# The down product of the first mixture's dense layer: one f32 product in place of three f16 ones

**Profiler page.** One profiled execution on the slowest core, in us unless ns is written; L12 is line 12 of the kernel. 1 busy time (PEld: TensorE's weight loads), 2 busy tenths in 40 slices (PEclk: granted clock), 3 DMA queues, 4 the chain that ended last, 5 costly groups with the idle time before them and its releaser, 6 DMA issues.

```text
span 1099.3 us, 20318 instructions
## 1 busy us (share of the span) xinstructions
PE 935.6 (85%) x6720; PEld 570.2 (52%) x6720; DVE 751.9 (68%) x1961; ACT 479.2 (44%) x1056; POOL 261.4 (24%) x230
## 2 busy tenths in 40 slices
PE   6979795886887999999998768888989898877785
PEld 3656554663654788888864423323333243345554
DVE  6474969689698666666654585796667857464666
ACT  4364552343424434444433213455665667622222
POOL 0313624142303244443320010100010011114453
PEclk9989997996988999999999986799989897788998
DMA  9461020015165111111108582513180054243231
GB/s 296 161 208 42 1 78 1 20 39 168 43 215 192 54 51 50 50 50 50 50 31 212 103 196 30 97 30 69 49 112 35 2 148 121 78 154 92 82 95 34
DMA packets 70386, 98.67 MB, mean 90 GB/s; under 512 B 8812, under 2 KB 57199, under 8 KB 67984
## 3 DMA queue, kind: packets, MB, share of 16 engines
q1 hardware_dynamic: 60144, 61.67, 20.8%
q0 software_dynamic: 10144, 35.69, 11.9%
HBM read 71.04 MB, written 27.15 MB: 89 GB/s over the span
## 4 chain that ended last, share of the span: by engine, by line
PE 51%; DVE 30%; DMA 5%; ACT 5%; issue 4%; another core or an unknown queue 2%; SPq 0%; POOL 0%; POOLq 0%; ACTq 0%; DVEq 0%
PE pb L1047 10%; PE pb L1067 7%; DVE MX L2052 5%; PE pb L1159 4%; PE pb L1068 3%; DMA QS<-qd 3%; PE pb L810 3%; PE pb L846 3%; PE pb L833 3%; PE pb L1137 2%; PE pb L1183 2%; PE pb L889 2%; PE pb L879 2%; ACT EX L1477 2%
## 5 line engine op out<-in xcount | busy, mean ns | idle before, releaser
L1415 ACT ACTIVATE m<-pb,b1m 128x128 f32<-128x128 f32 x404 | 114.9, 368 | 175.2 <-PE pb L1047 147.7
L2052 DVE TENSOR_REDUCE MX<-pb 128x1 f32<-128x512 f32 x256 | 158.3, 681 | 42.8 <-PE pb L1137 42.5
L1477 ACT ACTIVATE EX<-pb 128x512 f32<-128x512 f32 x256 | 136.9, 599 | 113.2 <-PE pb L1183 112.2
L1047 PE MATMUL pb<-xt,w1h 128*128 128x128 f16 x1616 | 158.2, 222 | 5.0 <-issue 4.0
L1067 PE MATMUL pb<-w,mh 128*128 x404 | 149.6, 379 | 11.8 <-DVE ml L1949 11.3
L1047 PEld LDWEIGHTS pb<-xt,w1h 128*128 x1616 | 121.2, 99 | 42.7 <-issue 7.1
L1047 PE MATMUL pb<-xt,w1l 128*128 128x128 f16 x808 | 113.4, 221 | 1.4 <-issue 1.4
L1068 PE MATMUL pb<-w,ml 128*128 x404 | 110.1, 272 | 0.1
L804 PE MATMUL pb<-identh 128*128 128x512 f16 x373 | 94.8, 407 | 12.6 <-DVE identh L1586 6.7
L1137 PE MATMUL pb<-KS,QS 48*128 48x512 f32 x256 | 69.1, 524 | 21.8 <-DVE MX L2052 11.5
L1159 PE MATMUL pb<-EX,VA 128*32 128x512 f32 x512 | 83.9, 719 | 1.1 <-ACT OS L1273 1.0
(11 more groups left out here) (324 smaller groups left out, 1603.2 us busy)
## 6 DMA issues: line engine op xcount, KB each, us to landing
SR<-in_w1m SPq DMA_DIRECT2D x20, 512.0 KB, 5.1
SR<-in_w2m SPq DMA_DIRECT2D x12, 512.0 KB, 5.2
KS<-kd SPq DMA_DIRECT2D x48, 128.0 KB, 5.6
QS<-qd POOLq DMA_DIRECT2D x18, 256.0 KB, 10.2
kd<-KHL POOLq DMA_DIRECT2D x8, 512.0 KB, 5.8
vd<-VAB POOLq DMA_DIRECT2D x4, 1024.0 KB, 4.3
rows<-HL POOLq DMA_DIRECT2D x8, 512.0 KB, 4.0
GB<-outs SPq DMA_DIRECT2D x8, 512.0 KB, 7.3
```

What stands on the lines that cost most here:

```text
L1047: ins = pe.matmul(k.ap[:, h4 * TOK:(h4 + 1) * TOK], wt[:, bass.ds(regs[j], 128)], M.xt[j % 2][:, xc, :], start=i == 0, stop=i == 5)
L1415: ins = act.activation(M.m32[x % 2][:, h4, :], k.ap[:, h4 * TOK:(h4 + 1) * TOK], M.func, bias=M.b1[:, bass.ds(reg + 4 * g + h4, 1)], scale ...
L1477: act.activation(EX[m % len(EX)][:, i, :], k.ap, ACT.Exp, scale=0.25).then_inc(k.out, 1)
L2052: v.tensor_reduce(mx[:, t, 2 * s + j:2 * s + j + 1], k.ap, AX.X, ALU.max).then_inc(k.out, 1)
```

**Starting point.**

| | before |
|---|---|
| time, median of 3 runs | 1082.76 us (1082.18 to 1092.71) |
| profiled execution | span 1099.3 us, no separate time of its own is recorded |
| mean granted TensorE clock in it | 0.914 |
| PE busy | 935.6 us (85%) |
| DVE (VectorE) busy | 751.9 us (68%) |
| ACT (ScalarE) busy | 479.2 us (44%) |
| POOL (GpSimd) busy | 261.4 us (24%) |
| 100 to 137 us (second round): PE, DVE, ACT, POOL busy | 29.30, 32.15, 22.29, 19.45 us |
| 155 to 184 us (third round): PE, DVE, ACT, POOL busy | 18.75, 27.14, 16.88, 18.30 us |
| 270 to 310 us (end of the stage): PE, DVE, ACT, POOL busy | 36.81, 29.58, 16.46, 9.84 us |

**Computes.**

```python
f_diff = (v - attn_feat) @ W_diff.T + b_diff + q
h = _layernorm(f_diff, ln_g, ln_b)
mlp = gelu(h @ W1.T + b1, approximate=False) @ W2.T + b2      # W1 1024x256, W2 256x1024
out = mlp + f_diff
return _layernorm(out, ln_g, ln_b)
```

**Change tried.** The Gelu output is kept as f32 alone (eight buffers in place of four) and multiplied with the f32 weight `W2f`, which is loaded as it is. ScalarE's second Gelu, GpSimd's subtraction and the making of W2's two halves (two chunks of 128x1024 on ScalarE and VectorE) go; the factor 1/64 at VectorE's addition goes too. The 1 MB load of `W2f` stands before the chunks of W1 in the queue; the two loads of W2's chunks behind them are gone.

```diff
-        W2x = [WA(f"W2x_{i}", 128, 8 * D, dt=F16) for i in range(2)]
+        W2f = WA("W2f", 128, 8, D)
...
-        G32 = [MZ(f"G32_{i}", 128, S) for i in range(4)]
-        GT = [MZ(f"GT{i}", 128, 2, S, dt=F16) for i in range(8)]
+        G32 = [MZ(f"G32_{i}", 128, S) for i in range(8)]
+        MZ.at += 8 * K
...
-        splits = dict(a=(cut(*W1x, a["W1T"].rearrange("p c n -> p (c n)")) + cut(*W2x, a["W2T"].rearrange("p c n -> p (c n)")), SR0, turn(4, 3)),
+        splits = dict(a=(cut(*W1x, a["W1T"].rearrange("p c n -> p (c n)")), SR0, turn(2, 3)),
...
                 load("wd", Wqkv[:, ::3, :, :], a["Wqkv"][:, ::3])
+                load("wd", W2f[:, :, :], a["W2T"])
...
@@ TensorE, mlp(b) @@
                 for hc in range(8):
                     k = Sx.take()
+                    made.append(k.ev)
...
-                w.wait_ge(*lo_token("a"))
+                w.wait_ge(sem("d_wd"), 2 * 16)
                 for t in range(4):
...
-                        w.wait_ge(sem("g_lo"), 8 * b + hc + 1)
-                        for n, (i, x) in enumerate(((0, 0), (0, 1), (1, 0))):
-                            ins = pe.matmul(k.ap[:, 0:D], GT[hc][:, i, t * 128:(t + 1) * 128], W2x[x][:, hc * D:(hc + 1) * D],
-                                            start=hc == 0 and n == 0, stop=hc == 7 and n == 2)
+                        w.wait_ge(*made[hc])
+                        ins = pe.matmul(k.ap[:, 0:D], G32[hc][:, t * 128:(t + 1) * 128], W2f[:, hc, :], start=hc == 0, stop=hc == 7)
...
@@ ScalarE, mlp(b) @@
-                    w.wait_ge(sem("g_lo"), max(8 * b + hc - 3, 0))
-                    for dst in (G32[hc % 4][:, :], GT[hc][:, 0, :]):
-                        ins = act.activation(dst, k.ap, ACT.Gelu, bias=pp[:, 4 + hc:5 + hc], scale=1.0 / WS)
-                    ins.then_inc(k.out, 1)
+                    act.activation(G32[hc][:, :], k.ap, ACT.Gelu, bias=pp[:, 4 + hc:5 + hc], scale=1.0 / WS).then_inc(k.out, 1)
...
@@ VectorE, mlp(b) @@
-                    v.scalar_tensor_tensor(out=q[:, t, :], in0=k.ap[:, 0:D], scalar=1.0 / WS, in1=q[:, t, :], op0=ALU.mult, op1=ALU.add).then_inc(k.out, 1)
+                    v.tensor_tensor(q[:, t, :], k.ap[:, 0:D], q[:, t, :], ALU.add).then_inc(k.out, 1)
...
@@ GpSimd, mlp(b) @@
                 for hc in range(8):
-                    w.wait_ge(*Sx.take().ev)
-                    pool.tensor_tensor(GT[hc][:, 1, :], G32[hc % 4][:, :], GT[hc][:, 0, :], ALU.subtract).then_inc(sem("g_lo"), 1)
+                    Sx.skip(1)
                     yield
```

More of the change, by code:

```diff
@@ L635, in fetch @@
                     load(slot_of[tag, i], shaped(buf, src), src)
-                ahead = 10 if tag == "p" else 3 if tag == "m" else 2 if tag == "o" else len(ring)
+                ahead = {"a": 2, "p": 10, "m": 3, "o": 2}.get(tag, len(ring))
                 if tag == "m":
@@ L860, in mlp @@
                 w.wait_ge(*lo_token("a", 1))
+                made = []
                 for hc in range(8):
                     k = Sx.take()
+                    made.append(k.ev)
                     w.wait_ge(*k.before)
@@ L1118, in qprep @@
                     yield from pause(GAP)
-                w.wait_ge(sem("d_wd"), 16)
+                w.wait_ge(sem("d_wd"), 2 * 16)
                 w.wait_ge(*k.ev)
```

**Forecast.** TensorE bounds the stage during attention and down products; between them it waits for VectorE's chain. 21 us of relief minus 9 us of added TensorE work gives about 12 us faster: 1071 us, range 1058 to 1086.

**After the run.** Faster: a run takes 1.1% less time than it did.

| | before | after |
|---|---|---|
| time, median | 1087.47 us (1082.18 to 1092.71, 4 runs) | 1068.74 us (1066.20 to 1076.17, 4 runs) |
| ratio, 95% interval | | 0.9888 (0.9847 to 0.9928) |
| PE busy, 0 to 300 us of the profiled execution | 248.27 us | 268.23 us |
| POOL busy, 0 to 300 us | 93.50 us | 54.69 us |
| last write of X in the first attention starts (the end of the changed stage) | 312.8 us | 294.9 us |

The kernel became 1.1% faster by the ratio: 12 us of 1087, with 8 to 17 inside the interval. Ratios here are of runs in the fast state alone; each of the two experiments timed 10 times (the subtractions put back, and the additions late) has two slow runs, which its median takes in.

The account below looks back on a forecast made before the run.

Parts of the forecast that it names:

- TensorE's price: Down products in f32: 0.86 us more for each of 16 token tiles, 14 us in all, +8 to +9 us on the path.
- VectorE's relief by rounds: VectorE's chain: 6 us each off second and third rounds, 4 fourth, 3 last, 2 for W2's chunks at the start: 21 us.
- Half of the disturbance goes: VectorE beside GpSimd: subtractions go, but additions stay, start earlier and disturb other work; only half the disturbance counted as gone.
- ScalarE had room: ScalarE in the changed stage: the 32 Gelus removed were mostly idle room; no gain of their own was counted.
- The other side: Earlier additions hit HT and r, VectorE's chain keeps its length, 14 us of f32 products join the path, lower clock: 1095 us.

**Why the prediction was right.**

The forecast was 1071 us, 12 us faster than 1082.76. The measured medians are 1068.74 us against 1087.47, 18.7 us apart; the ratio is 0.9888 (0.9847 to 0.9928), which is 12 us.

**The main cause.** GpSimd's 32 subtractions held up VectorE, and VectorE's results were what TensorE waited for. VectorE runs in a fixed order: HT (the f16 halves of the dense layer's input), then r and XB (a context term for the next attention and its factors), and only then the additions to the residual Q, which empty the PSUM banks that TensorE's next down product needs. With the subtractions alone put back into the new kernel, the time was that of the kernel before (ratio 0.9993, 0.9945 to 1.0040) and the stage ended at 313.7 us, against 294.9 without and 312.8 before; TensorE does not wait for GpSimd there, and ScalarE did for 1.2 us in all. With them taken out of the old kernel (its third product then read the high half again, at the same size), the stage ended at 289.5 us and the time was 1059.6 us, ratio 0.9755. From 100 to 300 us TensorE's waits for Q fell from 15.0 us in the kernel before to 2.1 us in the new one (10.8 us with the subtractions put back), and in the first 300 us TensorE was busy 268 us instead of 248.

**TensorE's price.** The forecast said 0.86 us more for each of 16 token tiles, read from the attention's f32 products, 14 us in all, of which 8 to 9 us on the path. A tile took 3.46 us instead of 2.64, 0.82 us more. On the path the price came out somewhat smaller. The new kernel's stage ends 5.4 us later than that of the old kernel without subtractions, and 3.9 us later than with one f16 Gelu as well. But the new kernel reached the second round's attention 0.8 and 3.3 us before these two (at 80.44 us, against 81.27 and 83.78), so behind that point it lost 6.2 and 7.2 us: the price is about 6 to 7 us. This is worked out by difference from single profiled executions; no run had the f32 products as its only change. The medians differ by 9 to 10 us. The rest is not assigned: the second attention, which no change touches, varied between 336 and 346 us from one kernel's execution to the next.

**VectorE's relief by rounds.** The forecast gave 2 us for the start, 6 each for the second and third rounds, 4 for the fourth and 3 for the last, before the price. The attention products of the second, third and fourth rounds began at 81.90, 136.27 and 201.27 us before and at 80.44, 129.72 and 188.14 us after. So the new kernel led by 1.5, 6.6 and 13.1 us, and at the stage's end by 17.9: net gains of 1.5 us (start), 5.1 (second round) and 6.5 us (third), then 4.8 us for the last two rounds together. The fourth round's net was nothing: at its end VectorE's norm of the layer's output led by 12.6 us. TensorE was already full there (21.02 of 23 us busy before), and the four tiles took 13.83 us in a row. The last round gained about 5 us net where the forecast had about zero (3 us less 3.5 us of products).

**The term that was mis-sized, and the luck in the sum.** The relief of VectorE's chain behind the start was 19 us in the forecast; with the subtractions gone from the old kernel the stage ended 23.3 us earlier, of which up to 2.3 us can be TensorE's own waits for the low half. The price was 9 us in the forecast and 6 to 7 by difference. Both misses point the same way, and the stage ended 17.9 us earlier where the sum has 12. So the mechanism was right, and that the ratio gives just 12 us is in part luck: its interval, 8 to 17 us, is as wide as the misses.

**Where the last round gained.** VectorE again, in the norm of X that feeds the mixture's input. Before, its operations ran beside the last five subtractions: from the statistics at 271.43 us to the end of XN it took 10.4 us, and TensorE stood 2.1 us for XN. After, from 257.23 us, it took 5.6 us and TensorE did not wait. Over this piece the lead grew from 14.2 to some 19 us, and about 1 us of it was given back on the last four tiles. The chain of waits before (start us, us, engine, tile, line):

```profile
278.65 3.14 DVE XN L1754 x4
...
281.83 1.09 PE pb L810 x8
282.93 4.29 PE pb L879 x24
```

and after:

```profile
263.13 0.87 PE pb L811 x8
264.01 3.46 PE pb L881 x16
```

TensorE's clock has a small part in it. The first of the last four tiles took 4.29 us before, instead of 2.64, with a granted clock of 0.64 from 282 to 285 us, between its upper level (2.4 GHz) and its lower (1.2 GHz); after, the clock was 1.00 there. That is 1.7 us, for which the forecast had no term. Both kernels also had a slow stretch that did not decide. The windows show the kernel before (us, PE busy, PEld, DVE, ACT, POOL, PEclk, DMA share, GB/s):

```profile
268.00:273.00 5.00, 5.00 (x19) 2.18 (x17) 4.97 (x10) 1.26 (x2) 0.38 (x1) 0.54 0.31 92
```

and after:

```profile
242.00:253.00 11.00, 10.04 (x43) 4.99 (x43) 10.22 (x45) 3.83 (x5) 2.89 (x2) 0.60 0.72 200
```

```profile
253.00:258.00 5.00, 4.55 (x27) 2.33 (x28) 4.97 (x12) 1.76 (x4) 0.00 (x0) 1.00 0.65 214
```

Before, 36 products of the inner layer took 9.98 us at 0.54, and 7.93 us after at 1.00; but they ended at 278.5 us, over 3 us before VectorE's XN. After, 12 products took 4.69 us at 0.60, and 2.75 us before; behind them TensorE stood 1.2 us for the routing matrix Rh anyway (4.7 us before).

**Half of the disturbance goes.** The forecast held that GpSimd's own additions stay and will disturb other VectorE work, and counted half of the disturbance as gone. They moved from r and XB (11.0 us in the second round before, 2.2 after) onto the HT work (5.14 us before, 8.24 after). With the additions held back to their old place, the HT work took 2.05 us and r with XB 10.3 us. Against the undisturbed 2.05 and 2.2 us, VectorE lost 11.9 us in the second round before and 6.2 us after: half, as the forecast said, and its 6 us for the round. With the additions at their old place it lost 8.0 us, and the stage ended 6.7 us later, some 5 of them due to the place. So it also matters which work is disturbed, which the forecast did not price.

**ScalarE had room.** With the second Gelu back, the time was unchanged (1068.74 us) and the stage ended 2.4 us later.

**The other side.** The forecast's way to a slower kernel was that VectorE's chain keeps its length while all 14 us of f32 products come onto the path: 1095 us. Putting the subtractions back gave the first half of it. The stage then ended only 0.9 us later than before (3.4 us, counted from the second round's attention), and the time equalled that of before. So most of the 14 us of longer products seem to have fitted into TensorE's waits; this kernel also lacks the second Gelu and TensorE's wait for the low half, so their price alone is not shown by it.

**What to carry to other kernels.**

An operation of GpSimd that hardly anybody waits for (2.3 us of TensorE's time here) can still set the time, by making small VectorE operations beside it as long as itself; look for VectorE durations far above the same line's smallest, and ask which GpSimd operation ended with them. More TensorE work can be a good trade where TensorE waits for VectorE, and a bad one where it is already full: price it by round, not by the total. When GpSimd work is taken away, what was queued behind it moves forward, so ask what it will then disturb.

**What the runs showed of the hardware.**

In these traces VectorE operations that read SBUF twice, and casts and scalar operations on SBUF alone, often end with the GpSimd operation beside them: 2.31 us for 128x4 elements, against 0.16 us undisturbed, beside an addition of 2.35 us. The eight operations that write UZ from PSUM took 0.798 to 0.811 us each in both kernels, though six of them ran wholly or partly beside GpSimd. The norm's statistics, which read SBUF once, took 1.39 us for four beside a subtraction (at 234.4 us of the kernel before, overlapping by 1.1 us), as they did alone. The Trainium skill says so in "SBUF — State Buffer", section "Who interferes with whom": VectorE and GpSimd share a port pair as an exclusive lock, held for a whole instruction; VectorE contends for it in a two-port mode, or with two SBUF inputs against a GpSimd operation that reads SBUF. The traces agree, with the numbers above. GpSimd lost little by it here: its subtraction took at least 1.142 us, 1.157 in the median and 1.602 at most, its additions 2.16 to 2.53 us.

The time of the second attention, untouched in all these kernels, varied by 9 us (336.3 to 345.5 us) between profiled executions; why is open. A difference of some microseconds is better read at the end of the changed stage than from the whole.
